# A graph layer kernel: gathered rows scaled on ScalarE, one merged near product, 128 head groups, lane parts in three VectorE operations

## The chip, the cores and the metric

One core of one Trainium2 chip. The metric is the device time of one execution in microseconds; the kernel before takes 1404.72 us (median of 3 runs, 1404.27 to 1405.18). Lower is better.

## The reference

Two layers over 12,500 nodes of 128 features and 200,000 edges, whose targets `dst` are sorted and dense at low node numbers (a node number grows with the square of the edge number); `src` is random.

```
x = layernorm(x + relu(segment_sum(edge_weight[:, None] * (x @ w)[src], dst) + b))
x = layernorm(x + mlp(concat([x, segment_sum(edge_attr, dst)])))     # W1: 256 x 256, relu, W2: 128 x 256
```

The kernel sums `weight * x[src]` first and multiplies by `w` afterwards. All data is float32.

## The kernel before

**Groups.** The edge list is cut into 391 groups of 512 edges, each of four tiles of 128 edges. The first `HEAD` groups ("head groups", 124 of them) have many edges per node; the other 267 are "sparse groups". The main loop of every engine runs over slots `i`, one sparse group per slot, and work for the head groups is laid beside it.

**A sparse group in slot i.** GpSimd issues four indirect DMAs (`gather`, L801), which fetch 128 rows of `x` each into `rows`, a ring of `ROWS_RING` = 5 groups; before group i it waits for the near product of group i - 5. VectorE makes `onehot` (L875), 32 columns per tile. ScalarE multiplies it by the edge weights into `weighted` (`weigh`, L1369), for slot i + 1, at the start of its slot i. TensorE's `near(i)` makes four products of `onehot` with `attr_sb` (L1614), in slots 10 to 133 four more for the edge attributes of a head group (L1620), and then, once `weighted` and the gathered rows are there, four of `weighted` with `rows` (L1626). A float32 product shows in the trace as two MATMUL rows. ScalarE copies the result to `staged` (L1378), TensorE's `place` spreads it over a window of nodes (L1594, L1604), and VectorE adds it to `area` (L1128).

**A head tile.** Here no row is gathered. VectorE makes `lanes` (128 x 128 for each of three bf16 parts of the weight, in one operation of 384 columns, L1103) and `keys` (L1107). TensorE multiplies them (L1639, three products per piece; a tile has one piece, or two if it spans more than five nodes), ScalarE copies each piece into `A` (L1394, shown as `big`), and VectorE adds the first column of nodes (L1118). Tiles are collected into chunks of up to 64 nodes. A full chunk is multiplied with `x`, which is kept in SBUF, in 98 products (L1654). A planner at build time hands out tiles and chunk products to the slots so that each slot gets about the same share; it starts tiles in slot 11 and ends 16 slots before the last sparse group.

**Set-up.** The tables that all this needs are made in slots 0 to 9: ScalarE turns planes of indices and weights there (L1438, L1444, L1451, L1472), between the copy of one near product and the next `weigh`. Every three blocks of nodes ("units") that are complete go through the dense layers (L1667 to L1705), spread over eight slots.

Each engine works through its list in order, and waits only on semaphores.

Of the kernel before, what the change touches and what calls it, by code (L numbers as in the profile page):

```python
# [13 lines left out]
ALU = mybir.AluOpType  # L14
# [3 lines left out]
P = 128  # L18
SLOTS = 4
# [6 lines left out]
HEAD = 124  # L26
# [5 lines left out]
ROWS_RING = 5  # L32
ATTR_RING = 4
# [16 lines left out]
X_EARLY = 5  # L50
X_SLOTS = (9, 20)
# [19 lines left out]
def build(nc, x, src, src_tail, dst, dst_tail, weight, weight_tail, attr, w0, b0, w1, b1, w2, b2, out):  # L71
# [58 lines left out]


    chunk_first = [0]
    for t in range(1, TILES + 1):
        lo, hi = chunk_first[-1] / SLOTS, t / SLOTS
        nodes = middle(hi) - middle(lo)
        edges = (hi - lo) * GROUP
        slack = 4.0 * sqrt(edges) * (2 * N / E) * (hi * GROUP / E) + 1.5
        if nodes + slack > REACH:
            chunk_first.append(t - 1)
    chunk_first.append(TILES)  # L140
# [223 lines left out]
    with ctx:  # L364
# [18 lines left out]
        attr_sb = sbuf("attr_sb", [P, ATTR_RING, SLOTS, D])  # L383
        rows = sbuf("rows", [P, ROWS_RING, SLOTS, D])
        head_attr = sbuf("head_attr", [P, HEAD_ATTR_RING, SLOTS, D])
        onehot = sbuf("onehot", [P, 2, SLOTS, NEAR])
        weighted = sbuf("weighted", [P, 2, SLOTS, NEAR])
# [112 lines left out]
        x_loaded = sem("x_loaded")  # L500
# [25 lines left out]
        attr_loaded = [sem(f"attr_loaded{i}") for i in range(ATTR_RING)]  # L526
        head_attr_loaded = [sem(f"head_attr_loaded{i}") for i in range(HEAD_ATTR_RING)]
        gathered = [sem(f"gathered{i}") for i in range(ROWS_RING)]
# [46 lines left out]
        X_LOADS = X_PARTS + 1  # L575

        def x_loads_for(blocks):

            k = -(-blocks // X_LOAD)
            return k + 1 if k == X_PARTS else k  # L580
# [25 lines left out]
        def attr_count_of(i):  # L606

            return 16 * sum(attr_loads(j) for j in range(i % ATTR_RING, i + 1, ATTR_RING))

# [12 lines left out]
        assert ATTR_RING == 4 and TILE_BANKS == 4  # L622
# [58 lines left out]
        def _(sp):  # L681
# [6 lines left out]
            def load_attr(i):  # L688

                to, semaphore = attr_sb[:, i % ATTR_RING, :, :], attr_loaded[i % ATTR_RING]  # L690
# [15 lines left out]

            for i in range(ATTR_RING):
                load_attr(i)
# [3 lines left out]
            def load_x(k):  # L712
# [9 lines left out]
                if k == X_EARLY:  # L722
# [3 lines left out]
                             ).then_inc(x_loaded, 16)  # L726
                if k == X_PARTS - 1:
                    sp.dma_start(x_res[0:LAST_ROWS, BLOCKS - 1, :], x[(BLOCKS - 1) * P:N, :]).then_inc(x_loaded, 16)
# [11 lines left out]
            for i in range(SLOTS_ALL):  # L740
                if i < NS:
# [4 lines left out]
                    j = i + ATTR_RING  # L746
# [43 lines left out]
        def _(pool):  # L790
# [3 lines left out]
            def gather(i):  # L794

                wait(pool, near_ready, i - ROWS_RING + 1)
                if HEAD + i == FULL:
                    pool.wait_ge(tail_zeroed, 2)
                for c in range(SLOTS):
                    if lines(i, c):  # L800
                        pool.indirect_dma_start(rows[:, i % ROWS_RING, c, :], None, x,  # L801
# [28 lines left out]
        def _(dve):  # L830
# [392 lines left out]
            for i in range(SLOTS_ALL):  # L1223
# [64 lines left out]
                if i - 1 in unit_at:  # L1288
                    if unit_at[i - 1] == order[0]:
                        dve.wait_ge(x_loaded, 16 * X_LOADS)  # L1290
# [524 lines left out]
```

## Time and profile before

| | |
|---|---|
| median of three runs | 1404.72 us |
| the profiled execution, its own time | 1406.57 us |
| span of that execution in the profile | 1404.8 us |
| mean granted TensorE clock | 0.945 |
| TensorE busy | 1255.4 us (89%) |
| GpSimd busy | 1050.0 us (75%) |
| VectorE busy | 997.0 us (71%) |
| ScalarE busy | 771.8 us (55%) |

The span runs from the first to the last instruction. "Busy" counts the time in which an engine had an instruction under way; issuing and waiting are left out. PE is TensorE, DVE is VectorE, ACT is ScalarE, POOL is GpSimd.

### The profile page before, as it was taken

The page shows a single profiled execution, that of the slowest core. Times are in us where ns is not written, and L with a number is a line of the kernel's source. Part 1 is how long each engine was busy: PE and PEld are TensorE (multiplying, and loading weights), DVE is VectorE, ACT ScalarE, POOL GpSimd, SP SyncE. Part 2 cuts the span into 40 slices and gives each one's busy share as a digit, 9 for nine tenths or more (in the row PEclk, how much of TensorE's full clock was granted, in tenths as well). Part 3 has the DMA queues.
Part 4 walks back from the last instruction along what each step waited for, and adds up shares of the span by engine and source line. Part 5 has one row for each costly group of instructions (what it writes and reads, how often), then busy time and mean ns, then how long its engine had stood idle before and what let it go on. Part 6 is the DMA issues. An engine that isn't in the chain of part 4 may idle for free.

```text
span 1404.8 us, 42093 instructions
## 1 busy us (share of the span) xinstructions
PE 1255.4 (89%) x14312; PEld 868.7 (62%) x14312; DVE 997.0 (71%) x3458; ACT 771.8 (55%) x2349; POOL 1050.0 (75%) x1073
## 2 busy tenths in 40 slices
PE   3478799998988999999999998999999999999775
PEld 1355567665656656665666675675666677677544
DVE  5887678887865896668868675767768766775344
ACT  7935455646563565645645564565655656664332
POOL 7777777777777777777777777777777777777771
PEclk9557999999999999999999999999999999999988
DMA  6466766555555555555533433443443334344441
GB/s 203 118 189 183 208 173 170 163 159 145 163 160 153 151 164 158 163 161 157 155 110 109 109 110 105 110 113 112 109 114 105 110 108 115 106 110 118 117 113 35
DMA packets 217717, 190.86 MB, mean 136 GB/s; under 512 B 25346, under 2 KB 183024, under 8 KB 217504
## 3 DMA queue, kind: packets, MB, share of 16 engines
q1 hardware_dynamic: 181908, 116.05, 27.9%
q0 software_dynamic: 34144, 70.00, 19.4%
q8 instruction: 119, 1.95, 0.6%
q10 hardware_dynamic: 1452, 2.10, 0.5%
q14 instruction: 94, 0.77, 0.2%
HBM read 181.64 MB, written 6.40 MB: 134 GB/s over the span
## 4 chain that ended last, share of the span: by engine, by line
PE 40%; POOL 28%; issue 12%; DVE 9%; DMA 5%; ACT 5%; DVEq 1%; ACTq 1%
POOL rows L801 28%; PE chunk_ps L1654 11%; PE tile_ps L1639 10%; DMA rows<-in_x_dram,src_s 3%; PE near_ps L1614 3%; PE dense_ps L1678 2%; PE group_ps L1594 2%; PE near_ps L1626 2%; PE group_ps L1604 2%; PE dense_ps L1695 2%; DMA head_attr<-in_attr_dram 2%; PE dense_ps L1705 2%; DVE keys L1107 1%; DVE stats L1168 1%; DVE lanes L1103 1%
## 5 line engine op out<-in xcount | busy, mean ns | idle before, releaser
L801 POOL DMA_INDIRECT rows<-in_x_dram,src_s x1067 | 1048.8, 983 | 326.2 <-issue 318.3
L1639 PE MATMUL tile_ps<-keys,lanes 128*128 128x392 bf16 (+3 forms) x2148 | 406.1, 318 | 22.2 <-DVE keys L1107 12.2
L1394 ACT ACTIVATE big<-tile_ps 128x294 f32 (+3 forms) x716 | 311.9, 464 | 188.5 <-PE tile_ps L1639 172.5
L1369 ACT ACTIVATE weighted<-onehot,weight_s 128x32 f32<-128x32 f32 x1068 | 255.1, 310 | 199.3 <-DVE onehot L875 189.6
L1654 PE MATMUL chunk_ps<-big 128*64 128x128 f32 x4508 | 334.1, 284 | 0.0
L1103 DVE SCALAR_TENSOR_TENSOR lanes<-ramp,lane_t,parts_t 128x384 bf16<-128x384 f16 x496 | 301.6, 608 | 0.0
L1654 PEld LDWEIGHTS chunk_ps<-big 128*64 128x64 f32 x4508 | 243.1, 138 | 92.2 <-issue 91.6
L1639 PEld LDWEIGHTS tile_ps<-keys,lanes 128*128 128x128 bf16 x2148 | 193.3, 103 | 143.4 <-issue 44.1
L1128 DVE TENSOR_TENSOR area<-area,group_ps 128x128 f32 (+11 forms) x267 | 86.7, 325 | 239.0 <-PE group_ps L1604 231.0
L1378 ACT ACTIVATE staged<-near_ps 128x256 f32<-128x256 f32 (+1 forms) x267 | 114.2, 428 | 192.7 <-PE near_ps L1626 186.1
L1118 DVE TENSOR_TENSOR big<-big,tile_ps 128x98 f32 x473 | 155.1, 328 | 84.5 <-ACT big L1394 75.9
L1107 DVE TENSOR_SCALAR keys<-ramp,key_t 128x196 bf16<-128x196 f16 (+7 forms) x496 | 188.1, 379 | 0.0
L1626 PE MATMUL near_ps<-rows,weighted 128*32 128x128 f32 x2136 | 114.5, 287 | 48.9 <-DMA rows<-in_x_dram,src_s 46.0
L1594 PEld LDWEIGHTS group_ps<-places,staged 128*128 128x128 f32 x534 | 91.3, 201 | 68.9 <-ACT staged L1378 37.6
L1594 PE MATMUL group_ps<-places,staged 128*128 128x68 f32 (+11 forms) x534 | 107.8, 286 | 28.2 <-ACT staged L1378 28.2
L1614 PE MATMUL near_ps<-attr_sb,onehot 128*32 128x128 f32 x2136 | 118.4, 295 | 6.0 <-DMA attr_sb<-in_attr_dram 6.0
L1604 PE MATMUL group_ps<-places,staged 128*128 128x68 f32 (+11 forms) x534 | 113.2, 295 | 0.0
L1626 PEld LDWEIGHTS near_ps<-rows,weighted 128*32 128x32 f32 x2136 | 63.7, 114 | 62.3 <-issue 45.5
L875 DVE TENSOR_TENSOR onehot<-iota,local_s 128x128 f32<-128x128 f32 x267 | 76.0, 285 | 17.2 <-PE near_ps L1626 9.1
L1604 PEld LDWEIGHTS group_ps<-places,staged 128*128 128x128 f32 x534 | 86.6, 204 | 0.0
L1614 PEld LDWEIGHTS near_ps<-attr_sb,onehot 128*32 128x32 f32 x2136 | 43.0, 110 | 69.6 <-issue 57.5
L882 DVE TENSOR_SCALAR places<-iota,place_s 128x64 f32<-128x64 f32 (+11 forms) x267 | 75.8, 284 | 0.0
(206 smaller groups left out, 1026.5 us busy)
## 6 DMA issues: line engine op xcount, KB each, us to landing
attr_sb<-in_attr_dram SPq DMA_DIRECT2D x1032, 64.0 KB
head_attr<-in_attr_dram SPq DMA_DIRECT2D x124, 256.0 KB
rows<-in_x_dram,src_s POOLq DMA_INDIRECT x1067
big<-in_x_dram SPq DMA_DIRECT2D x13, 448.0 KB
out_dram<-hT SPq DMA_DIRECT2D x30, 192.0 KB
attr_sb<-in_attr_dram SPq DMA_DIRECT2D x8, 256.0 KB
plane_i<-in_dst_dram ACTq DMA_DIRECT2D x1, 780.0 KB, 7.0
plane_i<-in_src_dram SPq DMA_DIRECT2D x1, 780.0 KB, 7.2
```

Source lines behind the costliest of these rows:

```text
L801: pool.indirect_dma_start(rows[:, i % ROWS_RING, c, :], None, x, bass.IndirectOffsetOnAxis(ap=src_s[:, i, c:c + 1], axis=0)).then_inc(gath ...
L1103: V.scalar_tensor_tensor(lanes[:, k % TILE_RING, :, :], ramp[:, 0:P].unsqueeze(1).to_broadcast([P, PARTS, P]), lane_t[:, g, s:s + 1], part ...
L1107: V.tensor_scalar(keys[:, k % TILE_RING, 0:n], ramp[:, 0:n], key_t[:, g, s:s + 1], None, ALU.is_equal).then_inc(keys_ready, 1)
L1118: V.tensor_tensor(to, to, tile_ps[first_piece[k] % TILE_BANKS][:, 0:BLOCKS], ALU.add).then_inc(tile_added, 1)
L1369: ins = S.activation(weighted[:, i % 2, s, :], onehot[:, i % 2, s, :], ACT.Copy, scale=weight_s[:, i, s:s + 1])
L1394: S.activation(A[:, half_of[c], :, bass.ds(at + (node + skip), n - skip)], product[:, :, skip:n], ACT.Copy).then_inc(tile_copied, 1)
L1594: T.matmul(group_ps[:, P:P + w], staged[:, b, 0, :], places[:, b, 0:w], start=True, stop=True)
L1604: T.matmul(group_ps[:, 0:w], staged[:, b, 1, :], places[:, b, 0:w], start=True, stop=True).then_inc(group_ready, 1)
L1614: T.matmul(near_ps[NEAR * s:NEAR * (s + 1), 0:D], onehot[:, b, s, :], attr_sb[:, i % ATTR_RING, s, :], start=True, stop=True)
L1626: ins = T.matmul(near_ps[NEAR * s:NEAR * (s + 1), D:2 * D], weighted[:, b, s, :], rows[:, i % ROWS_RING, s, :], start=True, stop=True)
L1639: ins = T.matmul(tile_ps[v % TILE_BANKS][:, 0:n * BLOCKS], lanes[:, k % TILE_RING, r, :], keys[:, k % TILE_RING, node * BLOCKS:(node + n) ...
L1654: ins = T.matmul(chunk_ps[CHUNK * k:CHUNK * (k + 1), 0:D], A[:, half_of[c], 2 * pair + k, 0:CHUNK], x_res[:, 2 * pair + k, :], start=(pair ...
```

## The change

- `HEAD` goes from 124 to 128, so there are 263 slots for 391 groups. The chunk boundaries are found anew (`chunks_of`): the head's 512 tiles make 25 chunks where 496 tiles made 23.
- ScalarE multiplies the gathered rows in place (four operations of 128 x 128), not the one-hot (four of 128 x 32). It does so for slot i + 1 at the end of its slot i, after all tile copies, and waits there for the gathered rows.
- Attributes and rows lie side by side in `edges`, one ring of four groups, and the near product of a tile is one product of 256 columns with `onehot`. The product for the head's attributes comes ahead of it.
- `lanes` is made by three operations with one tensor input each, of 128 columns.
- The load of `x` has five semaphores in turn in place of one.

```
-HEAD = 124
+HEAD = 128
-ROWS_RING = 5
-ATTR_RING = 4
+RING = 4
...
+    def chunks_of(reach):
+
+        firsts = [0]
+        for t in range(1, TILES + 1):
+            lo, hi = firsts[-1] / SLOTS, t / SLOTS
+            nodes = middle(hi) - middle(lo)
+            count = (hi - lo) * GROUP
+            slack = 4.0 * sqrt(count) * (2 * N / E) * (hi * GROUP / E) + 1.5
+            if nodes + slack > reach:
+                firsts.append(t - 1)
+        return [*firsts, TILES]
+    chunk_first = min((chunks_of(REACH - 0.25 * k) for k in range(64)),
+                      key=lambda firsts: (len(firsts), -min(b - a for a, b in zip(firsts, firsts[1:]))))
...
-                wait(pool, near_ready, i - ROWS_RING + 1)
+                wait(pool, near_ready, i - RING + 1)
...
-                V.scalar_tensor_tensor(lanes[:, k % TILE_RING, :, :],
-                                       ramp[:, 0:P].unsqueeze(1).to_broadcast([P, PARTS, P]), lane_t[:, g, s:s + 1],
-                                       parts_t[:, :, g, s:s + 1].to_broadcast([P, PARTS, P]), ALU.is_equal, ALU.mult)
+                for r in range(PARTS):
+                    V.tensor_scalar(lanes[:, k % TILE_RING, r, :], ramp[:, 0:P], lane_t[:, g, s:s + 1],
+                                    parts_t[:, r, g, s:s + 1], ALU.is_equal, ALU.mult)
...
-                act.wait_ge(onehot_ready, i + 1)
-                for s in range(SLOTS):
-                    ins = S.activation(weighted[:, i % 2, s, :], onehot[:, i % 2, s, :], ACT.Copy,
-                                       scale=weight_s[:, i, s:s + 1])
+                tiles = [c for c in range(SLOTS) if lines(i, c)]
+                act.wait_ge(gathered[i % RING], 64 * (i // RING) + 16 * len(tiles))
+                for c in tiles:
+                    ins = S.activation(rows[:, i % RING, c, :], rows[:, i % RING, c, :], ACT.Copy,
+                                       scale=weight_s[:, i, c:c + 1])
                 ins.then_inc(weighted_ready, 1)
...
             for i in range(SLOTS_ALL):
-                if i + 1 < NS:
-                    if i + 1 == EARLY:
-                        act.wait_ge(weight_ready, SLOTS)
-                    weigh(i + 1)
                 if i < NS:
                     copy_tiles(tiles_in[i][0], min(tiles_in[i][0] + 1, tiles_in[i][1]))
                     copy_near(i)
...
                     deviate(1, unit(unit_at[i - 6]))
+                if i + 1 < NS:
+                    if i + 1 == EARLY:
+                        act.wait_ge(weight_ready, SLOTS)
+                    weigh(i + 1)
...
+                pe.wait_ge(attr_loaded[i % RING], attr_count_of(i))
                 pe.wait_ge(weighted_ready, i + 1)
-                rows_in = sum(1 for s in range(SLOTS) if lines(i, s))
-                pe.wait_ge(gathered[i % ROWS_RING], 64 * (i // ROWS_RING) + 16 * rows_in)
                 for s in range(SLOTS):
-                    ins = T.matmul(near_ps[NEAR * s:NEAR * (s + 1), D:2 * D], weighted[:, b, s, :],
-                                   rows[:, i % ROWS_RING, s, :], start=True, stop=True)
+                    ins = T.matmul(near_ps[NEAR * s:NEAR * (s + 1), 0:2 * D], onehot[:, b, s, :],
+                                   edges[:, i % RING, :, s, :], start=True, stop=True)
```

ScalarE in the set-up, before: its list in slots 6 and 7. `staged` is the copy of a near product, `src_t` the turning of a plane, and the `weighted` behind it is that of the next slot but one.

```order
L1378 ACTIVATE staged<-near_ps 128x256 [waits group_ready,near_ready]
L1451 ACTIVATE src_t<-plane_i 32x124 x8
L1369 ACTIVATE weighted<-onehot,weight_s 128x32 [waits onehot_ready,weight_ready]
L1369 ACTIVATE weighted<-onehot,weight_s 128x32 x3
L1378 ACTIVATE staged<-near_ps 128x256 [waits group_ready,near_ready]
```

And now, at the same place.

```order
L1383 ACTIVATE staged<-near_ps 128x256 [waits group_ready,near_ready]
L1456 ACTIVATE src_t<-plane_i 32x128 x8
L1374 ACTIVATE edges<-edges,weight_s 128x128 [waits gathered3]
L1374 ACTIVATE edges<-edges,weight_s 128x128 x3
L1383 ACTIVATE staged<-near_ps 128x256 [waits group_ready,near_ready]
```

The rows look alike, but the scaled rows behind `src_t` are those of the very next slot: the next near product, and the copy after it, now come behind the turning of the plane. Before, that product's weights had been made ahead of the turning.

TensorE in a slot with a head group, before: the three near products of a slot and the tile behind them.

```order
L1614 MATMUL near_ps<-attr_sb,onehot 32x128 [waits attr_loaded1,near_copied,onehot_ready]
L1614 MATMUL near_ps<-attr_sb,onehot 32x128 x3
L1620 MATMUL near_ps<-head_attr,attr_onehot 32x128 [waits head_attr_loaded1]
L1620 MATMUL near_ps<-head_attr,attr_onehot 32x128 x3
L1626 MATMUL near_ps<-rows,weighted 32x128 [waits gathered1,weighted_ready]
L1626 MATMUL near_ps<-rows,weighted 32x128 x3
L1639 MATMUL tile_ps<-keys,lanes 128x392 [waits tile_added,tile_copied,keys_ready]
```

And now, in such a slot, with the tile product ahead of it.

```order
L1639 MATMUL tile_ps<-keys,lanes 128x294 [waits tile_added,tile_copied,keys_ready]
L1639 MATMUL tile_ps<-keys,lanes 128x294 x2
L1621 MATMUL near_ps<-head_attr,attr_onehot 32x128 [waits head_attr_loaded1,near_copied,onehot_ready]
L1621 MATMUL near_ps<-head_attr,attr_onehot 32x128 x3
L1626 MATMUL near_ps<-edges,onehot 32x256 [waits weighted_ready,attr_loaded3]
L1626 MATMUL near_ps<-edges,onehot 32x256 x3
```

Four products are gone from every slot; the remaining four stream twice the columns, and all of them stand behind the scaling on ScalarE. Over the whole program the chunk products (L1654, now L1656) go from 2254 to 2450 and the tile products (L1639) from 2148 to 2244.

## Rows read from the trace of the kernel before

**Rows 1.** The page: busy time of each engine.

```profile
PE 1255.4 (89%) x14312; PEld 868.7 (62%) x14312; DVE 997.0 (71%) x3458; ACT 771.8 (55%) x2349; POOL 1050.0 (75%) x1073
```

**Rows 2.** The gathers, L801: durations in ns, first and last start, idle before them.

```profile
L801 POOL DMA_INDIRECT rows<-in_x_dram,src_s x1067: 940/944/1597, 3.1 to 1375.9; - x178
...
  issue: 318.3, 1044
  PE near_ps L1626: 6.7, 22
```

**Rows 3.** Busy time by stretch: PE, PEld, DVE, ACT, POOL, clock, DMA, GB/s.

```profile
60.00:90.00 30.00, 20.86 (x196) 15.45 (x198) 22.38 (x70) 15.45 (x48) 22.74 (x24) 0.50 0.67 187
1200.00:1300.00 100.00, 96.81 (x1199) 73.94 (x1200) 66.77 (x235) 56.40 (x183) 76.23 (x79) 0.98 0.40 112
```

**Rows 4.** Waits from 207 to 1300 us: total, times, longest.

```profile
PE near_ps L1626 <- DMA rows<-in_x_dram,src_s: 28.9, 26, 3.4
PEld near_ps L1626 <- ACT weighted L1369: 10.0, 9, 2.1
```

**Rows 5.** Timeline: first gather of slot 31, its near product, first gather of slot 35.

```profile
166.01 0.98 POOL L801 DMA_INDIRECT rows<-in_x_dram,src_s  x1 [0.30 <-issue]
...
183.17 0.40 PE L1626 MATMUL near_ps<-rows,weighted 128*32 128x128 f32 x8
...
186.50 0.95 POOL L801 DMA_INDIRECT rows<-in_x_dram,src_s  x1 [0.30 <-issue]
```

**Rows 6.** Timeline of PE, 801 to 815 us: start, us.

```profile
801.51 0.35 PE L1594 MATMUL group_ps<-places,staged 128*128 128x84 f32 x2
...
802.01 0.43 PE L1614 MATMUL near_ps<-attr_sb,onehot 128*32 128x128 f32 x8
802.25 0.40 PE L1626 MATMUL near_ps<-rows,weighted 128*32 128x128 f32 x8
802.58 3.06 PE L1654 MATMUL chunk_ps<-big 128*64 128x128 f32 x52
805.58 0.34 PE L1701 MATMUL dense_ps<-bias_parts,unit_rows 128*128 128x384 bf16 x1
...
812.56 2.16 PE L1639 MATMUL tile_ps<-keys,lanes 128*128 128x392 bf16 x12
814.56 0.33 PE L1667 MATMUL dense_ps<-bias_parts,unit_rows 128*128 128x384 bf16 x1
```

**Rows 7.** Groups of ACT by shape: busy us, mean ns, idle before.

```profile
L1378 ACT ACTIVATE staged<-near_ps 128x384 f32<-128x384 f32 x124 | 60.4, 487 | 73.7 <-PE near_ps L1626 72.3 <-issue 0.8
L1378 ACT ACTIVATE staged<-near_ps 128x256 f32<-128x256 f32 x143 | 53.8, 376 | 119.0 <-PE near_ps L1626 113.8 <-issue 3.6
```

**Rows 8.** Timeline of ACT in the set-up, slot 6.

```profile
49.50 0.36 ACT L1378 ACTIVATE staged<-near_ps 128x256 f32<-128x256 f32 x1
49.89 3.46 ACT L1451 ACTIVATE src_t<-plane_i 32x124 f32<-32x124 int32 x8
53.37 0.96 ACT L1369 ACTIVATE weighted<-onehot,weight_s 128x32 f32<-128x32 f32 x4
54.24 0.36 ACT L1378 ACTIVATE staged<-near_ps 128x256 f32<-128x256 f32 x1
```

**Rows 9.** Timeline of DVE from 72.6 us.

```profile
72.60 0.61 DVE L1103 SCALAR_TENSOR_TENSOR lanes<-ramp,lane_t,parts_t 128x384 bf16<-128x384 f16 x1
73.13 0.26 DVE L1107 TENSOR_SCALAR keys<-ramp,key_t 128x196 bf16<-128x196 f16 x1
73.31 0.61 DVE L1103 SCALAR_TENSOR_TENSOR lanes<-ramp,lane_t,parts_t 128x384 bf16<-128x384 f16 x1
```

**Rows 10.** Timeline, all engines: a lanes operation and the gather that starts under it.

```profile
1213.37 0.61 DVE L1103 SCALAR_TENSOR_TENSOR lanes<-ramp,lane_t,parts_t 128x384 bf16<-128x384 f16 x1
...
1213.62 1.19 POOL L801 DMA_INDIRECT rows<-in_x_dram,src_s  x1 [0.30 <-issue]
```

**Rows 11.** Timeline: last gather of slot 246 and its near product.

```profile
1277.08 0.95 POOL L801 DMA_INDIRECT rows<-in_x_dram,src_s  x1 [0.30 <-issue]
...
1283.77 0.40 PE L1626 MATMUL near_ps<-rows,weighted 128*32 128x128 f32 x8
```

More of the change, by code:

```diff
@@ L50 @@
 X_EARLY = 5
+X_SEMS = 5
 X_SLOTS = (9, 20)
@@ L499, in build @@
         tail_zeroed = sem("tail_zeroed")
-        x_loaded = sem("x_loaded")
+        x_loaded = [sem(f"x_loaded{i}") for i in range(X_SEMS)]
         area_zeroed = sem("area_zeroed")
@@ L525, in build @@
         wide_known = sem("wide_known")
-        attr_loaded = [sem(f"attr_loaded{i}") for i in range(ATTR_RING)]
+        attr_loaded = [sem(f"attr_loaded{i}") for i in range(RING)]
         head_attr_loaded = [sem(f"head_attr_loaded{i}") for i in range(HEAD_ATTR_RING)]
-        gathered = [sem(f"gathered{i}") for i in range(ROWS_RING)]
+        gathered = [sem(f"gathered{i}") for i in range(RING)]
         onehot_ready = sem("onehot_ready")
@@ L606, in attr_count_of @@
         def attr_count_of(i):
-            return 16 * sum(attr_loads(j) for j in range(i % ATTR_RING, i + 1, ATTR_RING))
+            return 16 * sum(attr_loads(j) for j in range(i % RING, i + 1, RING))
         buffers = (s1, x1, s1[:, :, :].rearrange("p c d -> p (c d)"), hT,
@@ L621, in build @@
                         [near_ps, group_ps, chunk_ps, near_ps, group_ps])
-        assert ATTR_RING == 4 and TILE_BANKS == 4
+        assert RING == 4 and TILE_BANKS == 4
         def unit(u):
@@ L705, in load_head_attr @@
                              ).then_inc(head_attr_loaded[a % HEAD_ATTR_RING], 16)
-            for i in range(ATTR_RING):
+            for i in range(RING):
                 load_attr(i)
@@ L1094, in zero_tail @@
                 at = lines(i, 2)
-                for ring, buffer in ((ATTR_RING, attr_sb), (ROWS_RING, rows)):
-                    V.memset(buffer[:, i % ring, 2:4, :], 0.0).then_inc(tail_zeroed, 1)
+                for buffer in (attr_sb, rows):
+                    V.memset(buffer[:, i % RING, 2:4, :], 0.0).then_inc(tail_zeroed, 1)
             def make_keys(k):
@@ L1289, in _ @@
                     if unit_at[i - 1] == order[0]:
-                        dve.wait_ge(x_loaded, 16 * X_LOADS)
+                        for k in range(X_PARTS - X_SEMS, X_PARTS):
+                            wait_for_x(dve, k)
                     residual_0(unit(unit_at[i - 1]))
@@ L1611, in near @@
                 wait(pe, near_copied, i)
-                pe.wait_ge(attr_loaded[i % ATTR_RING], attr_count_of(i))
-                for s in range(SLOTS):
-                    T.matmul(near_ps[NEAR * s:NEAR * (s + 1), 0:D], onehot[:, b, s, :], attr_sb[:, i % ATTR_RING, s, :],
-                             start=True, stop=True)
                 a = attr_of(i)
@@ L1650, in contract @@
                 for pair in range(lo, hi):
-                    if products_before[c] == 0 and x_loads_for(2 * pair + 2) > x_loads_for(2 * pair):
-                        pe.wait_ge(x_loaded, 16 * x_loads_for(2 * pair + 2))
+                    if products_before[c] == 0:
+                        for block in (2 * pair, 2 * pair + 1):
+                            if block % X_LOAD == 0:
+                                wait_for_x(pe, block // X_LOAD)
                     for k in range(2):
```

36 lines of the change are left out of this document (12 added, 24 removed).

## The prediction, made before the changed kernel ran

> **What bounds the kernel now.** First the page: TensorE is busy 89% of the span and GpSimd 75% [rows 1]. Neither share says who leads, so the second view is the gathers. The engine idles 318.3 us, in 1044 pieces of 0.3 us, for nothing but issue, and only 6.7 us for a near product [rows 2]. One gather every (1375.9 - 3.1) / 1066 = 1.288 us, without a real gap, from 3.1 us to the end: GpSimd sets the length. What follows the last gather is 1404.8 - 1375.9 = 28.9 us.
>
> The third view, by stretch, shows how near TensorE stands behind it: 96.8% busy late in the run at nearly full clock, and at half clock (1.2 GHz) at 60 to 90 us [rows 3]. The waits say how much of TensorE is free: from 207 to 1300 us it waits 28.9 us for gathered rows, in 26 places [rows 4]. Each wait also hides the drain of the product ahead, 0.24 us between the starts of the two near products [rows 6], so 28.9 + 26 x 0.24 = 35 us are free of 1093. So two engines run level here, and the ring of five groups keeps GpSimd from noticing. In slot 31 the near product ends at 183.6 us, and the gather that a ring of four would hold back starts at 186.50 [rows 5]: 2.9 us are left of the shorter ring.
>
> **The change, part by part.**
>
> *Four sparse groups fewer.* 16 gathers x 1.288 = 20.6 us less for GpSimd. TensorE loses four slots of place and near, 802.58 - 801.51 = 1.07 us each [rows 6]: -4.3 us. Four head attribute products come back, with one set of eight rows each (0.24 [rows 6]) and a spreading product that I put at 0.2, an estimate: +1.7 us.
>
> *Sixteen tiles more.* The new tiles are the widest, nine nodes or 882 columns. Two tiles of 784 columns take 814.56 - 812.56 = 2.00 us [rows 6], so a new one takes 1.0 x 882 / 784 = 1.13 us: +18.0 us on TensorE.
>
> *Two chunks more.* A chunk is 196 MATMUL rows; 52 take 3.00 us [rows 6], so a chunk takes 11.3 us: +22.6 us. The head's gain on GpSimd is paid twice over on TensorE.
>
> *The merged near product.* Now eight rows start 0.24 us apart from the next eight, and the next operation starts 0.57 us after the first [rows 6]. Half the rows with twice the columns stream as many columns. I take no change (0), with a gain of up to 0.1 us per slot, 26 us in all, as the other end, since eight weight loads are gone; a loss is excluded, as the columns are the same.
>
> *ScalarE's scaling.* Four operations of 32 columns take 0.96 us [rows 8]. There is no row for 128 x 128. From 256 to 384 columns a copy goes from 376 to 487 ns [rows 7], 0.87 ns per column, so 96 more columns add 0.083 us, four of them 0.33 us: 1.29 us per group. The low end is no change. ScalarE goes from 55% to some 62% busy, no bound.
>
> *Where it stands.* Before, the weights for a product were made a slot ahead. Now the product of slot i + 1 waits for a scaling that is queued on ScalarE behind the last tile copies of slot i and behind gathered rows; the next tile's copy and the copy of the near product are queued behind it. In a slot in which TensorE leads, place and a first tile product (0.50 + 1.0 us [rows 6]) cover it: after its last piece a copy and 1.29 us have to pass. I put what shows at 0.03 us per slot, 7 us; the ends are 0 and 0.3 us per slot, 60 us, as a product already waited 10.0 us for weights made a slot earlier [rows 4].
>
> *In the set-up nothing covers it.* A slot of ScalarE's list takes 54.24 - 49.50 = 4.74 us [rows 8]. Now the near product comes behind the turning: 0.39 + 3.46 + 1.29 us and the product, at the half clock [rows 3] twice 0.57 us, make 6.3 us against some 5.15 of four gathers. In slots 5 to 8 that is 1.5 us each over today, in the others with shorter turnings about 1 us: 13 us late at slot 10, and the ring of four holds GpSimd back too. TensorE has room until slot 24 (70% busy at 60 to 90 us), so I carry 8 us, between 3 and 14.
>
> *Lane parts.* An operation of 384 columns starts 0.53 us before the next one; one of 196 columns with one tensor input 0.18 us [rows 9]. Three of 128 columns then take 0.48 to 0.54 us. No change for VectorE, whose idle quarter covers more. For GpSimd it may matter: a gather that started 0.25 us into a lanes operation took 1.19 us, where the median is 944 ns [rows 2, 10]. All gathers together are stretched by GpSimd's busy time less 1067 medians, 1050.0 - 1067 x 0.944 = 42 us [rows 1, 2], about 1 us of it other work. The new operations are shorter, so a gather held by one waits less: a gain between 0 and 42 us on GpSimd, 15 taken, and worth nothing while TensorE leads.
>
> *The Trainium skill* (SBUF — State Buffer, Who interferes with whom) says that VectorE shares a port pair with GpSimd, and takes it in two-port modes of one-input operations; by it the three new operations could each hold a gather. The trace agrees so far that the end of a VectorE operation is what the long gather waits for.
>
> **The sum.** GpSimd's line: 1404.8 - 20.6 - 15 + 1.3 (the last scaling) + 8 (set-up) = 1378. TensorE's line: its added work is 18.0 + 22.6 - 4.3 + 1.7 = +38.0 us. It eats the free time, 35 us; I take all of it, since now TensorE is late nearly everywhere. Then +8 for the set-up and +7 for late scalings, +1.3 at the end. Behind the last tiles TensorE has little to do; today a near product starts 6.7 us after the last gather of its slot [rows 11]; with GpSimd held by the ring it would be three groups, 3 x 5.15 = 15.5 us, so GpSimd is some 9 us further ahead and this end runs shorter by 9 us. Together 1404.8 + 38 - 35 + 8 + 7 + 1.3 - 9 = 1415. TensorE's line is the later, so it sets the time: 1415 on the span. The profiled execution itself took 1406.57 us, 1.9 more than the median shown; the difference of 10 us is put onto the median: 1415 us, 0.7% slower.
>
> **The rivals.**
>
> *GpSimd still leads (faster).* If TensorE's added work were covered, the time is 1378 us. For it: today it leads in every stretch, and ScalarE, which feeds TensorE's place and tile products, no longer waits for VectorE's one-hot. Against it: 38 us added to 35 free. It decides if TensorE gets 37 us cheaper than summed.
>
> *The merged product is cheaper.* At its other end, 26 us, the time is 1389 us. For it: eight weight loads fewer. Against it: the near rows are spaced by their columns.
>
> *The scaling is on the path.* At 0.3 us per slot, 60 us in place of 7, reduced by a part that overlaps with the other waits: about 1440 us. For it: it waits for both the last tile copy and the rows. Against it: the cover above.
>
> *The gathers are stretched, not relieved.* Four operations per tile, three of them new, may hold gathers more often than the two of today. If the 42 us double, GpSimd's line is 1378 + 15 + 42 = 1435 us, and it leads. Against it: each ends sooner than the 0.61 us of today's [rows 10]. The rule of the Trainium skill named above (SBUF — State Buffer) points this way.
>
> *Head and chunks cancel.* Parts of the above meet near 1405 us: no measurable change.
>
> **Chances.** My forecast (TensorE sets the time, 1408 to 1424): 0.38. Scaling on the path: 0.10. Stretched gathers: 0.06. About the same: 0.14. Merged product cheaper: 0.17. GpSimd leads: 0.15. The three that are slower sum to 0.54, the two that are faster to 0.32; 0.2% is about what a measurement of this kernel can tell from no change. The range of 8 in 10 leaves out most of the last rival and the upper end: 1380 to 1436.
>
> **What would show each step.** TensorE's line: gathers with idle time put down to the near product, far over 6.7 us; TensorE busy 97% or more in the middle and nearly no wait for gathered rows. Set-up: the copies of near products in slots 5 to 8 some 6.3 us apart, and the first such idle time of GpSimd near 50 us. Scaling: four operations in about 1.3 us, and waits of the near product for them. Near product: the operation behind it starts 0.57 us after its start. Lanes: three operations in about 0.5 us, and the mean gather under 0.98 us (1050.0 / 1067). I am wrong if the near product takes under 0.5 us, or if TensorE's idle time in the middle stays as large as now, since then the added work was covered elsewhere.

## The result, and the profile after

The changed kernel takes 1464.58 us (median of 4 runs, 1460.33 to 1465.2), the kernel before 1404.57 us beside it (1404.27 to 1405.18): ratio 1.042, 95% interval 1.040 to 1.044. It is 60 us slower; 1415 us were forecast, within 1380 to 1436. The direction was right, the size not. The profiled execution took 1464.94 us with a span of 1463.2 us.

The page after, busy time of each engine, answers to [rows 1].

```profile
PE 1286.6 (88%) x12660; PEld 839.8 (57%) x12660; DVE 1071.7 (73%) x4530; ACT 865.0 (59%) x2364; POOL 1011.0 (69%) x1057
```

TensorE has 31 us more, VectorE 75 us more, and GpSimd, with 16 gathers fewer, 39 us less. The view of the gathers, to hold against [rows 2]:

```profile
L804 POOL DMA_INDIRECT edges<-in_x_dram,src_s x1051: 938/944/1363, 2.9 to 1432.3; - x176
...
  issue: 288.3, 943
  PE near_ps L1626: 132.1, 107
```

GpSimd waits 132.1 us for near products where it waited 6.7: it no longer goes at its own pace. The chain of work that ended last shows what stands in its place; first before, then after.

```profile
PE 40%; POOL 28%; issue 12%; DVE 9%; DMA 5%; ACT 5%; DVEq 1%; ACTq 1%
```

```profile
PE 49%; SPq 16%; DVE 13%; DMA 7%; ACT 6%; issue 5%; POOL 3%; DVEq 1%; ACTq 0%
PE chunk_ps L1656 14%; PE tile_ps L1639 12%; SPq L700 10%; PE near_ps L1626 6%; DMA head_attr<-in_attr_dram 6%; SPq L707 5%; DVE lanes L1107 4%; POOL edges L804 3%; PE dense_ps L1680 3%; PE dense_ps L1697 2%; PE dense_ps L1707 2%; PE group_ps L1609 2%; PE group_ps L1599 2%; ACT edges L1374 2%; DVE keys L1110 2%
```

POOL falls from 28% to 3%. TensorE grows as forecast, but 16% lies on SPq, the queue of SyncE that issues the loads (L700 the attributes of a sparse group, L707 those of a head group). The forecast has no such term.

Where the time went, by stretch, in the columns of [rows 3]: two rows of before, then after.

```profile
100.00:200.00 100.00, 85.06 (x934) 57.76 (x933) 71.45 (x250) 50.94 (x153) 76.52 (x78) 0.83 0.66 189
...
207.00:1300.00 1093.00, 1041.36 (x12274) 723.06 (x12272) 800.14 (x2758) 616.62 (x1890) 833.88 (x851) 0.99 0.48 132
```

```profile
0.00:100.00 100.00, 40.96 (x231) 21.95 (x231) 59.82 (x201) 67.05 (x162) 66.51 (x74) 0.69 0.47 141
100.00:200.00 100.00, 72.36 (x660) 47.27 (x659) 73.99 (x313) 46.69 (x131) 65.44 (x69) 0.76 0.63 177
...
207.00:1300.00 1093.00, 1040.77 (x10590) 678.06 (x10588) 849.58 (x3649) 671.20 (x1839) 777.48 (x809) 0.99 0.46 129
```

The count in POOL's brackets is nearly that of the gathers. At 200 us 143 operations are done, before 158 (80 in the first 100 us): 15 x 1.29 = 19 us late. From 207 to 1300 us TensorE is busy 95.3% before and 95.2% after, and 42 operations of GpSimd fewer get done. So the free time of the middle was not eaten. The waits of that stretch say what fills it, against [rows 4]:

```profile
PE tile_ps L1639 <- DVE big L1121: 13.9, 18, 1.6
PE tile_ps L1639 <- DVE keys L1110: 12.0, 17, 1.2
PE near_ps L1621 <- DMA head_attr<-in_attr_dram: 11.4, 9, 2.7
PE near_ps L1626 <- ACT edges L1374: 10.6, 19, 2.0
PE chunk_ps L1656 <- DMA big<-in_x_dram: 2.9, 1, 2.9
```

The 28.9 us for gathered rows are gone, and other waits stand in their place: VectorE's, SyncE's loads, and ScalarE's scaling.

### The profile page after: what moved, and what is told of

Its sections match the earlier page's. It is cut to its first block, busy times and chain, and to the rows that moved or that the text cites. A ratio compares the mean times of both kernels' runs of the same rounds, so it can differ in the third digit from the quotient of the medians.

```text
span 1463.2 us, 39965 instructions
## 1 busy us (share of the span) xinstructions
PE 1286.6 (88%) x12660; PEld 839.8 (57%) x12660; DVE 1071.7 (73%) x4530; ACT 865.0 (59%) x2364; POOL 1011.0 (69%) x1057
## 3 DMA queue, kind: packets, MB, share of 16 engines
q1 hardware_dynamic: 180372, 116.05, 28.1%
## 4 chain that ended last, share of the span: by engine, by line
PE 49%; SPq 16%; DVE 13%; DMA 7%; ACT 6%; issue 5%; POOL 3%; DVEq 1%; ACTq 0%
PE chunk_ps L1656 14%; PE tile_ps L1639 12%; SPq L700 10%; PE near_ps L1626 6%; DMA head_attr<-in_attr_dram 6%; SPq L707 5%; DVE lanes L1107 4%; POOL edges L804 3%; PE dense_ps L1680 3%; PE dense_ps L1697 2%; PE dense_ps L1707 2%; PE group_ps L1609 2%; PE group_ps L1599 2%; ACT edges L1374 2%; DVE keys L1110 2%
## 5 line engine op out<-in xcount | busy, mean ns | idle before, releaser
L804 POOL DMA_INDIRECT edges<-in_x_dram,src_s x1051 | 1009.9, 961 | 421.6 <-issue 288.3
L1639 PE MATMUL tile_ps<-keys,lanes 128*128 128x294 bf16 (+3 forms) x2244 | 426.4, 319 | 30.7 <-DVE big L1121 15.6
L1107 DVE TENSOR_SCALAR lanes<-ramp,lane_t,parts_t 128x128 bf16<-128x128 f16 x1536 | 403.9, 333 | 0.0
L1656 PE MATMUL chunk_ps<-big 128*64 128x128 f32 x4900 | 353.3, 283 | 5.5 <-DMA big<-in_x_dram 5.5
L1656 PEld LDWEIGHTS chunk_ps<-big 128*64 128x64 f32 x4900 | 265.1, 138 | 129.5 <-issue 116.3
L1374 ACT ACTIVATE edges<-edges,weight_s 128x128 f32<-128x128 f32 x1051 | 331.7, 390 | 9.1 <-DMA edges<-in_x_dram,src_s 8.8
L1639 PEld LDWEIGHTS tile_ps<-keys,lanes 128*128 128x128 bf16 x2244 | 200.5, 103 | 180.7 <-issue 59.1
L1131 DVE TENSOR_TENSOR area<-area,group_ps 128x128 f32 (+10 forms) x263 | 85.4, 325 | 235.3 <-PE group_ps L1609 232.9
L1626 PE MATMUL near_ps<-edges,onehot 128*32 128x256 f32 x2104 | 180.3, 415 | 67.8 <-ACT edges L1374 66.8
L1110 DVE TENSOR_SCALAR keys<-ramp,key_t 128x686 bf16<-128x686 f16 (+7 forms) x512 | 186.2, 364 | 0.0
L1599 PE MATMUL group_ps<-places,staged 128*128 128x64 f32 (+10 forms) x526 | 106.0, 285 | 10.0 <-ACT staged L1383 9.5
L1609 PE MATMUL group_ps<-places,staged 128*128 128x64 f32 (+10 forms) x526 | 111.6, 296 | 0.0
L1621 PE MATMUL near_ps<-head_attr,attr_onehot 128*32 128x128 f32 x1024 | 58.8, 304 | 35.4 <-DMA head_attr<-in_attr_dram 33.6
L885 DVE TENSOR_SCALAR places<-iota,place_s 128x64 f32<-128x64 f32 (+10 forms) x263 | 73.5, 279 | 0.0
```

The lines of the kernel that those rows point to most:

```text
L804: pool.indirect_dma_start(rows[:, i % RING, c, :], None, x, bass.IndirectOffsetOnAxis(ap=src_s[:, i, c:c + 1], axis=0)).then_inc(gathered[ ...
L1107: V.tensor_scalar(lanes[:, k % TILE_RING, r, :], ramp[:, 0:P], lane_t[:, g, s:s + 1], parts_t[:, r, g, s:s + 1], ALU.is_equal, ALU.mult)
L1110: V.tensor_scalar(keys[:, k % TILE_RING, 0:n], ramp[:, 0:n], key_t[:, g, s:s + 1], None, ALU.is_equal).then_inc(keys_ready, 1)
L1374: ins = S.activation(rows[:, i % RING, c, :], rows[:, i % RING, c, :], ACT.Copy, scale=weight_s[:, i, c:c + 1])
L1599: T.matmul(group_ps[:, P:P + w], staged[:, b, 0, :], places[:, b, 0:w], start=True, stop=True)
L1609: T.matmul(group_ps[:, 0:w], staged[:, b, 1, :], places[:, b, 0:w], start=True, stop=True).then_inc(group_ready, 1)
```

## The experiments

All times are medians, and each ratio is to runs of the kernel before on the same chip at the same time; those had medians from 1405.25 to 1406.8 us. Steps between runs of different sessions are taken from the ratios. "Changed kernel" is the one under study.

**Undoing the parts.**

x1, `HEAD` 124 and the old chunk boundaries in the changed kernel.

```
-HEAD = 128
+HEAD = 124
```

> The changed kernel with HEAD at 124 and the old chunk boundaries; all else stays changed. Theory A (TensorE's added work is paid in full): 1465 less the 38 us summed for the wider head, about 1427. Rival B (the set-up and the late scalings are the loss, and the head's work would mostly be covered): 1465 less 10 or so, about 1455. If the head gains what GpSimd saves, it would be slower than 1465.

Measured: 1416.12 us, ratio 1.0066 (1.0042 to 1.0089). The wide head costs 48 us here, more than the 38 us of work; what the moved buffers have in it is seen from x5 on.

x2, one operation for `lanes`.

```
-                for r in range(PARTS):
-                    V.tensor_scalar(lanes[:, k % TILE_RING, r, :], ...
+                V.scalar_tensor_tensor(lanes[:, k % TILE_RING, :, :], ...
```

> The changed kernel with lanes made by one operation of 384 columns again. Three operations take 0.67 us from start to start where one took 0.53, and VectorE is 75 us busier. Theory: VectorE is no bound, TensorE waits for keys or for the added column in the middle about as long as before; under 5 us faster, about 1460 to 1465. Rival: VectorE's later operations keep TensorE waiting, 15 us or more faster, 1450 or less. Other side: long operations stretch the gathers again, but TensorE leads, so nothing slower than 1467.

Measured: 1452.77 us, 1.0328 (1.0295 to 1.0362), 12 us faster: the rival is nearer.

x3, both edits together.

> The changed kernel with the old head and the old lanes operation, so that the scaling of the rows, the merged product, the ring of four and the new product order are left. Theory A (only the set-up and nothing else costs): the before kernel plus the lateness of the set-up, 1405 plus 15 to 25, about 1425. Rival: the merged product and the freed VectorE wait win it back, 1405 or less. If head and lanes act apart, it is 1465 less the two single differences.

Measured: 1421.21 us, 1.0116 (1.0089 to 1.0144). With the old head, three operations (x1) are 5 us faster than one, with the wide head 12 us slower: head and lanes don't act apart.

x4, the scaling directly behind the copy of the near product.

```
                     copy_near(i)
+                if i + 1 < NS:
+                    if i + 1 == EARLY:
+                        act.wait_ge(weight_ready, SLOTS)
+                    weigh(i + 1)
```

(and taken out at the end of the slot)

> The changed kernel with the scaling for slot i + 1 directly behind the copy of near product i, ahead of the turning of planes and of all later copies of the slot. Theory (the scaling behind the turning costs the set-up: TensorE waited 45.9 us for it before 207 us): 15 to 25 us faster, about 1445, with the copies of near products in slots 5 to 8 some 5.2 us apart. Rival (the lost time of the set-up is made up later by free time, since TensorE leads only from 200 us on): within 5 us of 1465. Other side: 1.3 us of scaling ahead of the tile copies of each slot makes the tiles late, 1475.

Measured: 1474.92 us, 1.0503 (1.0469 to 1.0537), the other side. The first 100 us hold 82 operations of GpSimd for 74, but later TensorE waits for `s` and `hT`, two buffers of the dense layers, which ScalarE now makes behind the scaling (from 207 us on 5.5, 5.3 and 4.9 us in place of 0.2, 0 and 0.6), and more for VectorE (35.8 us for 25.9).

**The address of the loads.** SyncE's list from 500 us on, first of the changed kernel, then of the kernel before. Columns are start and duration of an issue.

```profile
500.68 2.59 SPq L707 DMA_DIRECT2D head_attr<-in_attr_dram  x1
503.31 3.21 SPq L700 DMA_DIRECT2D edges<-in_attr_dram  x4
506.56 1.64 SPq L707 DMA_DIRECT2D head_attr<-in_attr_dram  x1
508.24 3.21 SPq L700 DMA_DIRECT2D edges<-in_attr_dram  x4
```

```profile
503.06 0.33 SPq L704 DMA_DIRECT2D head_attr<-in_attr_dram  x1
503.43 2.29 SPq L697 DMA_DIRECT2D attr_sb<-in_attr_dram  x4
506.88 0.33 SPq L704 DMA_DIRECT2D head_attr<-in_attr_dram  x1
507.25 2.29 SPq L697 DMA_DIRECT2D attr_sb<-in_attr_dram  x4
```

The same loads of the same bytes take 5.80 and 4.85 us of SyncE's time in the two slots shown and follow each other without a gap; before, 2.62 us, with gaps. In x1 they are short again, so it is `HEAD`. It changes no load of a slot, but the tables ahead of the loaded buffers in SBUF: they are 160 bytes longer, and `edges` begins at byte 68128 of a partition, 32 past a multiple of 256, where it began at 67968, 128 past one.

x5, 32 unused bytes ahead of `edges`.

```
+        pad_a = sbuf("pad_a", [P, 8])
         edges = sbuf("edges", [P, RING, 2, SLOTS, D])
...
         head_attr = sbuf("head_attr", [P, HEAD_ATTR_RING, SLOTS, D])
+        pad_b = sbuf("pad_b", [P, 8])
```

> The changed kernel with 32 unused bytes per partition ahead of edges, and 32 behind head_attr. With HEAD at 128 the tables ahead of edges are 160 bytes longer, so edges and head_attr begin at 68128 and 84512 of a partition, 32 past a multiple of 64; with HEAD at 124 they began at a multiple. Now they do again; nothing else changes. Theory: loads into such addresses are slower, so SyncE's issues of a head group's load and of four attribute loads took 1.5 and 3.4 us at 500 to 600 us where they took 0.37 and 2.5 before; they should fall back to under 0.6 and 2.7, the waits for head_attr from 33.6 to under 20 us, and the time by 10 to 30 us, to about 1445. Rival: SyncE is late because TensorE leads and near products come in another rhythm; the time stays within 3 us of 1465 and the issues stay long.

Measured: 1448.85 us, 1.0295 (1.0266 to 1.0324), 16 us faster, as the theory had it.

x6, the kernel before, moved by the same 32 bytes to 160 past a multiple of 256.

> The kernel before with 32 unused bytes ahead of attr_sb and 32 behind head_attr, so that attr_sb, rows and head_attr begin 32 bytes past a multiple of 64. Theory of the address: SyncE's issues at 500 to 600 us grow from 0.37 and 2.5 us toward 1.5 and 3.4, TensorE waits longer for head_attr, and the time grows by 5 to 25 us. Rival (it is not the address): within 3 us of 1405.

Measured: 1406.26 us, 0.9997 (0.9983 to 1.001). The theory's 5 to 25 us didn't come. TensorE waits 24.1 us for `head_attr` in place of 9.9, but GpSimd leads here: it waits longer for the loads, and the kernel isn't slower. The median issue doesn't move either:

```profile
L706 SPq DMA_DIRECT2D head_attr<-in_attr_dram x124: 327/332/1953, 4.9 to 690.8; - x124
```

x7, 224 bytes in place of 32 (`pad_a` is `[P, 56]`).

> As the run with 32 bytes ahead of edges, but with 224, so that edges and head_attr begin at a multiple of 256. If 64 is what counts, the same time as that run within 3 us. If longer steps count (the Trainium skill, DMA: Bandwidth & Descriptors, How a descriptor splits into AXI transactions, has reads that start off a multiple of 256 fetch more than they need), another 3 to 10 us faster, and shorter issues.

Measured: 1433.97 us, 1.0195 (1.0165 to 1.0225), another 15 us. The view of the tile `head_attr`, which has minimum, median and maximum of an issue in ns, then waits: the changed kernel, x5, x7.

```profile
L707 SPq DMA_DIRECT2D head_attr<-in_attr_dram x128: 326/1432/2892, 4.4 to 767.8; - x128
...
  PE near_ps L1621: 33.6, 23
```

```profile
L709 SPq DMA_DIRECT2D head_attr<-in_attr_dram x128: 327/460/2542, 4.5 to 752.8; - x128
...
  PE near_ps L1623: 21.4, 14
```

```profile
L709 SPq DMA_DIRECT2D head_attr<-in_attr_dram x128: 326/332/2254, 4.4 to 736.4; - x128
...
  PE near_ps L1623: 7.2, 7
```

The median issue goes 1432, 460, 332 ns, the wait for the landing 33.6, 21.4, 7.2 us. All issues of attribute loads together take 845, 760 and 634 us of SyncE. From 32 to 64 the gain lies between 207 and 1300 us (820 operations of GpSimd for 809, where at 200 us both kernels have done 143), from 64 to 256 mostly before (150 at 200 us, then 825). The address is shown as a cause: nothing else differs but that the buffers behind `head_attr` lie 64 or 256 bytes further on. The changed kernel was not run at 128, where the kernel before has its buffers.

x8, the kernel before with the wide head, the new chunks and the semaphores of `x`, at 64 past a multiple of 256.

> The kernel before with HEAD at 128, the new chunk boundaries and the five semaphores of the load of x, and with the loaded buffers at a multiple of 64 bytes; scaling, near products, rings and lanes are those of before. Theory A (TensorE pays its 38 us in full): 1405 plus 38 less what of its 35 us of waiting goes, 1420 to 1440. Rival B (the ring of five and the old order leave room for it): GpSimd's 20.6 us less shows, 1385 to 1400.

Measured: 1409.38 us, 1.0025 (1.001 to 1.0041), between both theories. The median issue is far longer than the 460 ns of x5 at the same 64:

```profile
L709 SPq DMA_DIRECT2D head_attr<-in_attr_dram x128: 326/1192/2572, 4.7 to 728.4; - x128
```

x9, the same at a multiple of 256.

> The kernel before with HEAD at 128, the new chunk boundaries and the five semaphores of the load of x, and with 224 unused bytes ahead of attr_sb, so that attr_sb, rows and head_attr begin at a multiple of 256 bytes. At 64 it took 1409.4 us. Theory (the address is worth as much here as in the changed kernel, where 256 in place of 64 gave 15 us): 1395 to 1400, faster than before, as the ring of five lets GpSimd use its 20.6 us. Rival (head_attr waits are covered here, TensorE's busy 1277 us set the time): 1405 to 1409.

Measured: 1398.27 us, 0.9941 (0.9921 to 0.9961). At this address the wide head with its chunks is a gain by itself: GpSimd's waits for near products are only 18.4 us and its last gathers come sooner.

x10, the kernel before at a multiple of 256.

> The kernel before with 128 unused bytes ahead of attr_sb, nothing else. It began at 128 past a multiple of 256. GpSimd leads here with gathers of 0.94 us, so if the address only makes the loads of attributes faster, nothing is gained: within 3 us of 1405. If gathers land sooner or set-up waits go (9.9 us for head_attr, 6.0 for attr_sb), up to 8 us faster. Slower is not expected.

Measured: 1405.75 us, 1.000 (0.9987 to 1.0014). Where GpSimd leads, better loads give nothing.

**Lanes and set-up.** x11, the kernel before with three `lanes` operations (the edit of x2 the other way round).

> The kernel before with lanes made by three operations, nothing else. With HEAD at 124 in the changed kernel three operations came out 5 us faster than one (1416 against 1421), with HEAD at 128 12 us slower. Theory (where GpSimd leads, gathers are held less; where TensorE leads, VectorE's 75 us more make keys and added columns late): about 1398 to 1402, mean gather down from 983 ns to 965. Rival (VectorE's lateness costs here too, or nothing changes at all): 1405 to 1415.

Measured: 1388.96 us, 0.9885 (0.9866 to 0.9905), faster than both kernels. Its page and its gathers:

```profile
PE 1247.2 (90%) x14312; PEld 865.7 (62%) x14312; DVE 1048.0 (76%) x4450; ACT 763.5 (55%) x2349; POOL 1033.9 (75%) x1073
```

```profile
L801 POOL DMA_INDIRECT rows<-in_x_dram,src_s x1067: 940/944/1487, 2.9 to 1359.7; - x178
...
  PE near_ps L1626: 5.5, 18
```

GpSimd is busy 16.1 us less for the same gathers [rows 1], and the last one starts 16.2 us sooner [rows 2], with hardly a wait: what GpSimd saves, the kernel saves. The mechanism shows too: of the gathers that start under a `lanes` operation 98 of 170 take over 1.0 us in the kernel before, and 26 of 226 here. The chain of x11, though, is this:

```profile
PE 54%; DVE 20%; issue 6%; ACT 6%; POOL 5%; DMA 5%; DVEq 2%; SPq 1%; ACTq 1%
```

POOL has 5% of it, hardly more than in the changed kernel, while GpSimd waits 5.5 us for near products here and 132.1 us there. With two engines so level the waits say who leads, and the chain's shares don't.

x12, x7 with the scaling behind the copy of the near product in slots 0 to 9 only.

```
+                if i < 10 and i + 1 < NS:
...
-                if i + 1 < NS:
+                if 10 <= i < NS - 1:
```

> The changed kernel with edges at a multiple of 256 bytes and, in slots 0 to 9 only, the scaling for the next slot directly behind the copy of the near product; from slot 10 on it stays at the end of the slot. The same kernel without the move took 1434 us. With the move in all slots the set-up was 8 gathers (10 us) ahead at 100 us, but the time was 10 us longer. Theory (the set-up's gain is real and the loss came from the later slots): 1420 to 1426. Rival (what the set-up gives is taken back by TensorE, which is the bound later): 1432 or more.

Measured: 1421.87 us, 1.0114 (1.0087 to 1.0142). ScalarE in slots 5 and 6 of the changed kernel, then in slots 6 and 7 of x12:

```profile
53.46 0.38 ACT L1383 ACTIVATE staged<-near_ps 128x256 f32<-128x256 f32 x1 [1.28 <-PE near_ps L1626]
53.74 3.50 ACT L1456 ACTIVATE src_t<-plane_i 32x128 f32<-32x128 int32 x8
57.27 1.28 ACT L1374 ACTIVATE edges<-edges,weight_s 128x128 f32<-128x128 f32 x4
59.83 0.38 ACT L1383 ACTIVATE staged<-near_ps 128x256 f32<-128x256 f32 x1 [1.28 <-PE near_ps L1626]
```

```profile
53.46 0.38 ACT L1385 ACTIVATE staged<-near_ps 128x256 f32<-128x256 f32 x1
53.87 1.28 ACT L1376 ACTIVATE edges<-edges,weight_s 128x128 f32<-128x128 f32 x4
55.17 3.51 ACT L1458 ACTIVATE src_t<-plane_i 32x128 f32<-32x128 int32 x8
58.70 0.38 ACT L1385 ACTIVATE staged<-near_ps 128x256 f32<-128x256 f32 x1
```

A slot is 6.4 us in the first and 5.2 us in the second, where the near product is made under the turning of the plane and ScalarE doesn't wait.

x13, `ROWS_RING` at 4 in the kernel before.

> The kernel before with ROWS_RING at 4, nothing else. The profile of before left 2.9 us between a near product and the gather that a ring of four would hold. Theory (the ring of four alone costs little, as the scaling and TensorE make it bite): 1405 to 1409. Rival (it is the 16 us that the changed kernel keeps with the old head and lanes): 1418 or more.

Measured: 1407.12 us, 1.0005 (0.9991 to 1.0019). The shorter ring costs nothing by itself.

x14, x3 with the set-up order of x12.

> The changed kernel with HEAD at 124, one lanes operation, and in slots 0 to 9 the scaling directly behind the copy of the near product. Without the last it took 1421 us, with 146 gathers in the first 200 us where the kernel before has 158, 12 x 1.29 = 15.5 us. Theory (the set-up is all of the 16 us): 1405 to 1411. Rival (the ring of four, the scaling of later slots or the merged product hold the rest): 1415 or more.

Measured: 1411.75 us, 1.0031 (1.0019 to 1.0044): by the ratios 12 of the 16 us, just short of the theory.

x15, x12 with one `lanes` operation.

> The changed kernel with its wide head, edges at a multiple of 256 bytes, the set-up order mended and one lanes operation. With three lanes operations it took 1422 us. Theory (VectorE's later keys and added columns cost what they cost at the old address, 12 us): 1408 to 1412. Rival (with TensorE less held elsewhere the longer gathers cost as much as they win): 1418 or more.

Measured: 1407.02 us, 1.0005 (0.9991 to 1.0019). TensorE's waits from 207 to 1300 us, x12 first, then x15:

```profile
PE tile_ps L1645 <- DVE keys L1112: 15.9, 21, 1.7
PE tile_ps L1645 <- DVE big L1123: 15.2, 18, 1.6
```

```profile
PE tile_ps L1645 <- DVE keys L1112: 9.4, 14, 1.5
PE tile_ps L1645 <- DVE big L1123: 8.9, 14, 1.4
```

Of the 15 us between them 12.8 lie in these two waits.

x16, x9 with three `lanes` operations.

> The kernel before with what helped alone: HEAD at 128 with attr_sb at a multiple of 256 bytes (1398 us alone) and three lanes operations (1389 us alone); ring of five, separate near products and scaled one-hot stay. If the two add up: 1382 us, faster than both kernels by over 1%. Rival (TensorE, 1270 us busy and now led by nobody, pays for VectorE's lateness as in the changed kernel): 1395 to 1405.

Measured: 1409.48 us, 1.0018 (1.0005 to 1.0032). Two edits that gained 0.6% and 1.15% alone give nothing together: GpSimd waits 61.9 us for near products, TensorE 37.0 us for keys and added columns from 207 us on.

x17, x11 at a multiple of 256.

> The kernel before with three lanes operations (1389 us alone) and 128 unused bytes ahead of attr_sb, so that it begins at a multiple of 256. Theory (GpSimd leads there, with 5.5 us of waits for near products, so loads are covered): within 3 us of 1389. Rival (the 13.7 us for head_attr before 207 us are felt): 1380 to 1385.

Measured: 1390.71 us, 0.9892 (0.9863 to 0.992), as x11.

x18, the changed kernel with `HEAD` 124, the address at a multiple of 256 and the set-up order.

> The changed kernel with HEAD at 124, edges at a multiple of 256 bytes and the set-up order mended; three lanes operations, scaling, merged product and ring of four stay. Theory (scaling and merging cost about 6 us by themselves, as with the old lanes operation, 1412 to 1406, and three lanes operations relieve the gathers by 15): 1393 to 1399. Rival (they are free once the address is good): 1389. Other side (TensorE leads even with the old head and pays for VectorE's lateness): 1405 or more.

Measured: 1398.83 us, 0.9945 (0.9928 to 0.9962). Scaling, merging and the ring of four cost 0.5% against x17, and 0.3% in x14 against the kernel before. With the wide head the same comparison gives more: 0.6% with one `lanes` operation (x15 against x9) and 1.0% with three (x12 against x16).

**The ledger**, each row on top of the one above it:

| kernel | ratio | step |
|---|---|---|
| changed | 1.0420 | |
| loads at a multiple of 64 bytes (x5) | 1.0295 | 1.3% |
| at a multiple of 256 (x7) | 1.0195 | 1.0% |
| set-up order (x12) | 1.0114 | 0.8% |
| one lanes operation (x15) | 1.0005 | 1.1% |

In time: 31.6 us for both steps of the address, 11.4 and 15.3 us, of 59 us, and 1 us left. That nearly nothing is left is a balance: the wide head, which stays in the last row, gains 8 us (x9), and scaling, merging and the ring take back 9 (x15 against x9).

## Why the prediction was wrong

**What bounds the kernel.** Right. GpSimd led with TensorE level behind it: x10 and x6 change TensorE's loads and x13 the ring, and nothing moves; x11 relieves GpSimd by 16 us at the price of 51 us of VectorE, and all of the 16 show.

**Four sparse groups fewer, sixteen tiles, two chunks.** The work was sized right: the page has 426.4 us of tile products for 406.1 and 353.3 us of chunk products for 334.1, together 39.5 us for 40.6 forecast. But the step costed only work. A larger `HEAD` also moves the loaded buffers, from 128 past a multiple of 256 bytes to 32. From 32 to a multiple of 256 are 31 of the 60 us (x5, x7). Of these some 6 us (an estimate) are what 256 gives over the old 128: with the old head, x1 to x18 gain 17 us by this address and the set-up order together, and the order alone gives 11 to 12 (x7 to x12, x3 to x14). So about 25 us fall to what `HEAD` moved; no run has the changed kernel at 128. This is the largest miss, and nothing in the forecast stands for it: no term, no rival.

**"It eats the free time, 35 us; I take all of it."** Failed. TensorE stayed 95.2% busy from 207 to 1300 us, and the sign that I had named for being wrong did show. TensorE was what GpSimd waited for, yet it waited itself as long as before. The 28.9 us for rows became 11.4 for `head_attr`, 10.6 for the scaling, and 10.7 more for VectorE. An engine's free time is not a store that added work can use up: where it waits for one thing less, it meets the next wait.

**Lane parts.** The gain on GpSimd was right: 15 us forecast, 16 in x11, though the 15 was a choice between 0 and 42. That the long gather waits for the end of the VectorE operation was read from one row, [rows 10], which doesn't show it. "No change for VectorE" failed. The operations start like this:

```profile
851.53 0.76 DVE L1107 TENSOR_SCALAR lanes<-ramp,lane_t,parts_t 128x128 bf16<-128x128 f16 x3
852.20 0.40 DVE L1110 TENSOR_SCALAR keys<-ramp,key_t 128x686 bf16<-128x686 f16 x1
```

Three take 0.67 us up to the next one, not 0.48 to 0.54. I had priced them by a `keys` operation, which has one value per partition where these have two [rows 9]. And "whose idle quarter covers more" failed with it: when TensorE leads, VectorE's later keys are on its path, 15 us (x12 to x15), 12 (x2), 11 (x9 to x16). The same edit is +1.1% or -1.15% by who leads.

**In the set-up nothing covers it.** The mechanism and the pace were right: 6.4 us per slot where 6.3 were forecast. It began earlier. GpSimd waits for a near product from 34 us on, not from 50, since slots 1 to 4 turn planes too, and the last near product of slot 10 starts at 82.94 us for 65.96, 17 us late where I had 13. Of that I let TensorE win some back and carried 8 us; x7 to x12 gives 11.4 and x3 to x14 gives 12, both inside the 3 to 14 stated. The reason for the carry, "TensorE has room until slot 24", overlooked SyncE. Its loads are triggered by the late near products, and in slots 9 to 20 the load of `x` joins its queue. TensorE's longest waits before 207 us:

```profile
PE near_ps L1626 <- ACT edges L1374: 45.9, 11, 9.8
PE near_ps L1621 <- DMA head_attr<-in_attr_dram: 22.2, 14, 2.8
```

Before, the second was 9.9 us. How much of it the late products cause and how much the address is not separated; at a multiple of 256 (x7) 7.2 us are left.

**The merged near product and the scaling.** Right in the price of the operations:

```profile
851.94 0.64 PE L1626 MATMUL near_ps<-edges,onehot 128*32 128x256 f32 x8
852.51 1.92 PE L1639 MATMUL tile_ps<-keys,lanes 128*128 128x392 bf16 x12
```

0.57 us from start to start, as forecast, and four scalings in 1.28 us for 1.29. So "the merged product is cheaper" fell. TensorE's waits for the scaling in the middle are 10.6 us, over the 203 slots of that stretch 0.05 us per slot where I put 0.03 (the 10.0 us in [rows 4] are of PEld; PE itself had none for weights there). So the rival that came nearest in its number, 1440 us with "the scaling on the path" at 0.3 us per slot, is not what happened. But scaling, merging and the ring of four, with what is left in the set-up, cost more beside the wide head: 4 us (x14 against the kernel before) and 7 (x18 against x17) with the old head, 9 (x15 against x9) and 13 (x12 against x16) with the wide one. The forecast had 7 for late scalings. The span ends 30.8 us after the last gather in x18 and 28.6 in x17, as the scaling stands between them: 2 us of it. Where the rest lies was not settled.

**"This end runs shorter by 9 us."** Failed by 10. The last tile product starts at 1339.5 us, GpSimd's last wait for a near product ends at 1359.6 us, and after it GpSimd issues at its own pace again. The last gather starts at 1432.3 us, and the span ends 30.9 us later; 28.9 - 9 + 1.3 = 21 us were forecast. With no tiles left TensorE stops leading before the end, so GpSimd is not ahead there.

**The rivals.** "GpSimd still leads" (1378 us) fell with the 132.1 us that it waits for near products, and "head and chunks cancel" (1405 us) with the 60 us of the result. "Stretched gathers" fell: the mean gather is 961 ns for 983. By the rule named from the Trainium skill (SBUF — State Buffer, Who interferes with whom) the three one-input operations could each hold a gather; in x11 143 gathers take over 1.0 us, where before 202 did.

## What to carry to other kernels

A change of a size moves every buffer that is allocated behind it. Before forecasting, work out the new start addresses of what is loaded, and give such buffers a start at a multiple of 256 bytes, which was the best, or no different within the noise, in every comparison here. Then ask who leads after the change, not before it: an edit that eases one engine and loads another has either sign, and two edits that each gain can cancel when the first of them changes the leader. When TensorE leads, add the queue that issues its loads to the chain.

## What the runs showed of the hardware

- Loads of 512 bytes or 2 KB per partition into SBUF depend on the start in the partition. The packets of 512 bytes in the queue of these loads took in the mean 27.3 and 27.4 ns at a multiple of 256 (x10, x7), 27.5 at 128 past it (before), 28.1 at 160 (x6), 28.8 and 28.9 at 64 (x5, x8) and 29.7 at 32 (the changed kernel). The wait for `head_attr` in the kernel before is 8.4 us at 0 (x10), 9.9 at 128, and 24.1 at 160 (x6).
- What SyncE's issues make of it depends on the kernel as well. The median issue of a head group's load is 332 ns at 0 (x7), 460 at 64 (x5) and 1432 at 32 in the changed kernel, and 332 at 128 in x1; but in the kernel before it is 332 also at 160 (x6), and 1192 at 64 with the wide head (x8). The mechanism was not tested.
- The Trainium skill (DMA: Bandwidth & Descriptors, How a descriptor splits into AXI transactions) says of reads that a descriptor off a multiple of 256 bytes costs extra beats from the boundary below it. The start that moved here is where the loads write. 0 is indeed best, but 128 is nearly as good and 32 worse than 64, an order which that count of bytes doesn't give; the measurement decides.
- Three `TENSOR_SCALAR` operations of 128 bf16 columns with two values per partition hold VectorE 0.67 us, one operation of 384 columns 0.53 us. Yet GpSimd's gathers beside the three are shorter, 968 ns for 983 in the mean.
